# Causal attention: the wide diagonal masks move from TensorE into VectorE's maximum, the narrow ones share one mask product

## The diff under test

Three things change, all in the attention. The maximum's diagonal blocks of 384 and 512 columns (4 of the 12 maximum steps) get no mask product; VectorE adds a mask tile in SBUF to the scores, writes them back in place and takes the maximum, in one call of tensor_tensor_reduce, which waits in an instruction of its own. The maximum's diagonal blocks of 128 columns (4 heads in one buffer) get one mask product of 512 columns ahead of their scores in place of four of 128. The exponential's blocks of 128 columns are packed side by side, with one mask product of 256 columns for a pair of heads in place of two of 128. The diagonal blocks of 256 columns, and the wide ones of the exponential, keep their mask products.

```diff
--- before.py
+++ after.py
@@ -1278,6 +1278,7 @@
         identb = sb("identb", [P, P], BF16)
         mask_f = sb("mask_f", [P, 2, P])
         mask = sb("mask", [P, 2, P], BF16)
+        mask_end = sb("mask_end", [P, 512])
         cs = sb("cs", [P, TILES, 2, ROT])
         negh = sb("negh", [P, TILES])
         xb = sb("xb", [P, TILES, D])
@@ -1392,6 +1393,12 @@
         TAIL_USES = ["o1", "y0", "y1", "out0", "out1"]
         last_slots = batch_slots(BATCH - 1, last=True)
         tail_count = lambda use: last_slots[-1].start + len(last_slots[-1].uses) + TAIL_USES.index(use)
+
+        def pair_scores(pair, size):
+
+            if size > P:
+                return ps2[pair][:, :, 0:size]
+            return ps2[pair][:, 0, 0:2 * size].rearrange("p (h n) -> p h n", h=2)
 
         SETUP = 3
         block = ctx.enter_context(nc.Block())
@@ -1591,7 +1598,7 @@
                 c, i = EXP_STEPS[n]
                 size = 512 - max(0, i - 4 * c) * P
                 act.wait_ge(s2_done, G * (2 * STEPS) + (2 * n + pair) + 1)
-                nc.scalar.activation(prob[(2 * n + pair) % 4][:, :, 0:size], ps2[pair][:, :, 0:size], ACT.Exp, scale=SCORE_SCALE).then_inc(exp_done, 1)
+                nc.scalar.activation(prob[(2 * n + pair) % 4][:, :, 0:size], pair_scores(pair, size), ACT.Exp, scale=SCORE_SCALE).then_inc(exp_done, 1)
 
             def slot(S):
                 for n in range(STEPS):
@@ -1708,12 +1715,16 @@
                         continue
                     unit = FIRST_UNIT[n] + h // g
                     pe.wait_ge(max_done, G * QUAD_UNITS + unit + 1)
+                    scores = ps1[unit % 2][:, 0:g * size].rearrange("p (g n) -> p g n", g=g)
+                    masked_at_once = size == P
+                    if masked_at_once:
+                        nc.tensor.matmul(scores, identb[:], mask[:, 0].unsqueeze(1).broadcast_to([P, g, P]), start=True, stop=False)
                     for k in range(g):
-                        out = ps1[unit % 2][:, k * size:(k + 1) * size]
-                        last = nc.tensor.matmul(out, q1T[t % 2][:, j * P:(j + 1) * P], kT[t][h + k][:, 512 * c:512 * c + size],
-                                                start=True, stop=not diagonal)
-                        if diagonal:
-                            last = nc.tensor.matmul(out[:, size - P:size], identb[:], mask[:, 0], start=False, stop=True)
+                        masked_here = diagonal and size == 256
+                        last = nc.tensor.matmul(scores[:, k], q1T[t % 2][:, j * P:(j + 1) * P], kT[t][h + k][:, 512 * c:512 * c + size],
+                                                start=not masked_at_once, stop=(k == g - 1) if masked_at_once else not masked_here)
+                        if masked_here:
+                            last = nc.tensor.matmul(scores[:, k, size - P:size], identb[:], mask[:, 0], start=False, stop=True)
                     last.then_inc(s1_done, 1)
 
             def exp_step(G, t, n, pair):
@@ -1721,11 +1732,15 @@
                 first = max(512 * c, P * i)
                 size = 512 * (c + 1) - first
                 pe.wait_ge(exp_done, G * (2 * STEPS) + (2 * n + pair) + 1)
+                scores = pair_scores(pair, size)
+                masked_at_once = size == P
+                if masked_at_once:
+                    nc.tensor.matmul(scores, identb[:], mask[:, 1].unsqueeze(1).broadcast_to([P, 2, P]), start=True, stop=False)
                 for h in range(2):
-                    last = nc.tensor.matmul(ps2[pair][:, h, 0:size], kT[t][2 * pair + h][:, i * P:(i + 1) * P], q2T[t % 2][:, first:first + size],
-                                            start=True, stop=(i < 4 * c))
-                    if i >= 4 * c:
-                        last = nc.tensor.matmul(ps2[pair][:, h, 0:P], identb[:], mask[:, 1], start=False, stop=True)
+                    last = nc.tensor.matmul(scores[:, h], kT[t][2 * pair + h][:, i * P:(i + 1) * P], q2T[t % 2][:, first:first + size],
+                                            start=not masked_at_once, stop=(h == 1) if masked_at_once else i < 4 * c)
+                    if i >= 4 * c and not masked_at_once:
+                        last = nc.tensor.matmul(scores[:, h, 0:P], identb[:], mask[:, 1], start=False, stop=True)
                 last.then_inc(s2_done, 1)
 
             def value_step(G, t, n):
@@ -1822,6 +1837,11 @@
                     if h % g:
                         continue
                     unit = FIRST_UNIT[n] + h // g
+                    if size > 256 and P * (j + 1) == 512 * c + size:
+                        wait(dve, s1_done, G * QUAD_UNITS + unit + 1)
+                        scores = ps1[unit % 2][:, 0:size]
+                        nc.vector.tensor_tensor_reduce(scores, scores, mask_end[:, 512 - size:512], 1.0, MASKED, ALU.add, ALU.max, mx[:, c, j, h:h + 1]).then_inc(max_done, 1)
+                        continue
                     dve.wait_ge(s1_done, G * QUAD_UNITS + unit + 1)
                     nc.vector.reduce_max(mx[:, c, j, h:h + g], ps1[unit % 2][:, 0:g * size].rearrange("p (g n) -> p g n", g=g), AX.X).then_inc(max_done, 1)
 
@@ -1900,6 +1920,8 @@
             dve.drain()
             nc.vector.memset(k_rows[:, :, 24:27], 1.0)
             dve.wait_ge(weights_in, 7 * 16)
+            nc.vector.memset(mask_end[:, 0:512 - P], 0.0)
+            nc.vector.tensor_copy(mask_end[:, 512 - P:512], mask_f[:, 0])
             for n, use in enumerate(FIRST_USES[0:first_count("v0")]):
                 consume(use, first_count(use), 0, 0)
                 for h in range(QUAD):
```

## The computation

```
x = x + _L0_attn_a_ref(_layernorm(x), ...)
x = x + _L0_ffn_ref(_layernorm(x), ...)
x = x + _L0_attn_b_ref(_layernorm(x), ...)      # the stage of the change
x = x + _L0_ffn_ref(_layernorm(x), ...)

def _L0_attn_b_ref(x, Wq, bq, Wk, bk, Wv, bv, Wo, bo):
    Q, K, V = proj(Wq, bq), proj(Wk, bk), proj(Wv, bv)      # 16 heads of 8
    Q = _apply_rope(Q, cos, sin)
    K = _apply_rope(K, cos, sin)
    scores = jnp.einsum('bhqd,bhkd->bhqk', Q, K) * (1.0 / jnp.sqrt(hs))
    causal = jnp.tril(jnp.ones((T, T), dtype=bool))
    scores = jnp.where(causal, scores, -10000000000.0)
    att = jax.nn.softmax(scores, axis=-1)
    y = jnp.einsum('bhqk,bhkd->bhqd', att, V)
    return jnp.einsum('bth,oh->bto', y.transpose(0, 2, 1, 3).reshape(B, T, H), Wo) + bo
```

## Baseline

| what | value |
|---|---|
| measured time | 1702.81 us median of 3 (1693.58 to 1706.81) |
| profiled execution, its own time | 1702.03 us, span 1700.2 us |
| TensorE matmuls busy | 1210.8 us (71%), 9390 instructions |
| VectorE busy | 929.9 us (55%), 2091 instructions |
| ScalarE busy | 666.6 us (39%) |
| mean granted TensorE clock | 0.833 |
| attention's matmuls on ps1 and ps2 | from 779 to 1409 us of the span |
| in 900 to 1000 us: PE, DVE, ACT busy | 96.17, 69.22, 66.17 us, granted clock 1.00 |
| mask products of the maxima, L1716 | 512, 99.5 us busy |
| mask products of the exponentials, L1728 | 512, 102.0 us busy |
| maxima, L1826 | 608, 383.0 us busy |

### Its profile

The page is one execution under the profiler, slowest core; times in us unless marked ns, Lnnn a source line. Parts: engine busy times, 40 slices in busy tenths (PEclk is TensorE's granted clock), DMA queues, the critical chain, the costliest instruction groups (busy, mean ns, idle before and its releaser), DMA issues. The chain is left out here.

```text
span 1700.2 us, 26324 instructions
## 1 busy us (share of the span) xinstructions
PE 1210.8 (71%) x9390; PEld 819.7 (48%) x9390; DVE 929.9 (55%) x2091; ACT 666.6 (39%) x1151; POOL 566.8 (33%) x606
## 2 busy tenths in 40 slices
PE   3489698697443976026999989998999994449660
PEld 1268477486343876012344444444444432348660
DVE  4558567565362324256777767666666733523242
ACT  4334344242011433002557656665666672014330
POOL 3522413424145443640043015002400101454445
PEclk8789799797555988556999999998999996569785
DMA  7300100000202332310000010001001002032333
GB/s 277 121 1 2 38 1 8 19 2 25 66 25 90 101 102 83 94 45 13 19 8 8 8 45 8 14 14 40 7 8 32 8 1 66 29 104 89 94 91 92
DMA packets 102688, 80.48 MB, mean 47 GB/s; under 512 B 9120, under 2 KB 93344, under 8 KB 102176
## 3 DMA queue, kind: packets, MB, share of 16 engines
q1 hardware_dynamic: 94368, 61.97, 12.3%
q0 software_dynamic: 8192, 16.79, 3.4%
HBM read 36.52 MB, written 38.01 MB: 44 GB/s over the span
## 5 line engine op out<-in xcount | busy, mean ns | idle before, releaser
L1826 DVE TENSOR_REDUCE att_mx<-att_ps 128x1 f32<-128x512 f32 (+3 forms) x608 | 383.0, 660 | 159.6 <-PE att_ps L1716 114.5
L1594 ACT ACTIVATE att_prob<-att_ps 128x1024 f32<-128x1024 f32 (+3 forms) x384 | 297.6, 810 | 205.3 <-PE att_ps L1728 144.3
L1713 PE MATMUL att_ps<-att_kT,att_q1T 128*128 128x512 bf16 (+3 forms) x768 | 239.0, 341 | 31.8 <-DVE att_mx L1826 12.2
L1725 PE MATMUL att_ps<-att_q2T,att_kT 128*128 128x512 bf16 (+3 forms) x768 | 194.0, 329 | 1.8 <-ACT att_prob L1594 1.2
L979 POOL DMA_INDIRECT moe_fetched<-results,moe_fetch_i x128 | 129.4, 1011 | 124.2 <-DMA results<-moe_ys 63.6
L1713 PEld LDWEIGHTS att_ps<-att_kT,att_q1T 128*128 128x128 bf16 x768 | 74.4, 98 | 197.6 <-DVE att_mx L1826 144.5
L1739 PE MATMUL att_pso<-att_prob,att_v 128*32 128x512 f32 (+3 forms) x1536 | 164.7, 501 | 0.0
L970 POOL DMA_INDIRECT slots<-moe_rows,moe_place_i x128 | 123.6, 965 | 116.4 <-DVE moe_place_i L1208 41.2
L1245 DVE TENSOR_TENSOR moe_hid<-moe_gated,moe_ps_u 128x256 f32<-128x256 f32 (+1 forms) x128 | 62.1, 487 | 176.6 <-ACT moe_gated L1023 138.1
L1489 POOL CAST att_qm_rows<-att_nm 128x32 bf16<-128x32 f32 x48 | 15.6, 325 | 370.2 <-DVE att_nm L1835 366.0
L1728 PE MATMUL att_ps<-att_mask,att_identb 128*128 128x128 bf16 x512 | 102.0, 220 | 0.0
(11 more groups left out here) (269 smaller groups left out, 2459.0 us busy)
## 6 DMA issues: line engine op xcount, KB each, us to landing
slots<-fw_zeros SPq DMA_DIRECT2D x2, 5120.0 KB, 28.5
moe_xs<-slots SPq DMA_DIRECT2D x32, 320.0 KB
results<-moe_ys SPq DMA_DIRECT2D x32, 192.0 KB
moe_xb<-x SPq DMA_DIRECT2D x8, 512.0 KB, 5.1
results<-moe_ys SPq DMA_DIRECT2D x32, 128.0 KB
att_kT<-att_kT_all SPq DMA_DIRECT2D x64, 64.0 KB, 2.0
fw_xb<-in_x SPq DMA_DIRECT2D x16, 128.0 KB, 2.4
fw_xc<-in_x SPq DMA_DIRECT2D x16, 128.0 KB, 2.6
```

Of the source, the lines that this page charges most:

```text
L1594: nc.scalar.activation(prob[(2 * n + pair) % 4][:, :, 0:size], ps2[pair][:, :, 0:size], ACT.Exp, scale=SCORE_SCALE).then_inc(exp_done, 1)
L1713: last = nc.tensor.matmul(out, q1T[t % 2][:, j * P:(j + 1) * P], kT[t][h + k][:, 512 * c:512 * c + size], start=True, stop=not diagonal)
L1725: last = nc.tensor.matmul(ps2[pair][:, h, 0:size], kT[t][2 * pair + h][:, i * P:(i + 1) * P], q2T[t % 2][:, first:first + size], start=Tru ...
L1826: nc.vector.reduce_max(mx[:, c, j, h:h + g], ps1[unit % 2][:, 0:g * size].rearrange("p (g n) -> p g n", g=g), AX.X).then_inc(max_done, 1)
```

## On the chip

New time over old: 1.0053, so slower.

The kernel after takes 1707.35 us (median of 42 runs, 1693.52 to 1717.62) against 1698.21 us of the kernel before beside it (42 runs, 1686.97 to 1710.44). The ratio is 1.0053, with a 95% interval of 1.0037 to 1.0068: about 9 us slower. The profiled execution has a span of 1706.0 us.

What follows compares the result with a forecast made beforehand. TensorE and VectorE were taken to limit the attention in turn. Losses of 0.8 us (512-column steps) and 0.2 us (384) a quad, 1.0 us x 16, made it 16 us slower: 1719 us, 8 times in 10 between 1696 and 1748 us.

Steps and rivals of the forecast that it cites:

- take turns as the limit: Attention: a unit of maximum scores starts only once VectorE has read the unit two before; TensorE limits 384-column steps, VectorE 512-column steps.
- The direction and the range: Whole kernel: slower, 1719 us, 8 times in 10 between 1696 and 1748 us; chance 0.48 of slower by over 1%.
- The sum over the steps: Maximum steps: 0.8 us a quad lost with 512 columns, 0.2 us with 384; 1.0 us x 16 = 16 us slower.
- The removed products: 256 mask products leaving TensorE: at most 256 x 0.05 = 13 us, only where TensorE limits; no net gain in 384-column steps.
- The steps with 384 columns: VectorE would need 4 x 0.66 = 2.64 us against 2.63; with the buffers' hand-over 0.1 us worse each, 0.2 us a quad.
- The calls: VectorE's new masked maximum in the diagonal steps: 0.1 us more each, together with the 384-column steps 1.0 us a quad slower.
- the steps with 512 columns: Two steps of a quad, VectorE the limit: 2 x 4 x 0.1 = 0.8 us a quad lost.
- The call's own cost: VectorE: pass no dearer than a maximum, but probably a second instruction reads the accumulator (tiny operation 181 ns), partly overlapped: 0.1 us more.
- The forecast's rival: Read-out hidden, call costs what a maximum does; 384 steps gain 6 us, hand-overs up to 6 us: 1691 us; no chance given.
- The merged narrow masks: Merged mask products of the narrow blocks on TensorE: they stream the same columns, so save next to nothing.

## Afterwards

### Why the prediction was wrong

The words used here: a slot is one quad of heads, and its twelve steps (0 to 11) are read from the first exponential of one to that of the next. Steady slots are the six of the 16 that repeat to 0.02 us within a profile. A slot has 16 units of the maximum with a diagonal row of 384 or 512 columns, each one call now; the 384 columns fall in steps 1 and 9, the 512 columns in steps 4 and 11.

**The main cause.** The forecast said that TensorE and VectorE take turns as the limit and that the price of VectorE's new call decides, and that was right. The 9 us are that price less what the removed products give back. With the wide diagonal units left without any mask the kernel took 0.9974 of the time before, with VectorE's masked maximum on them it took 1.0053; so the 256 calls cost 0.79%, 13 us, and the 256 mask products that left TensorE gave back 0.26%, 4.4 us. With the wide part of the change alone the kernel took 1.0066 of the time before, with the narrow part alone 1.0001.

**The direction and the range: right.** It was slower, and 1707 us lies between 1696 and 1748 us. The time forecast, 1719 us, was 16 us over the kernel before as it was known then, and the chances leaned towards a loss of more than 1%. Measured were 9 us, 0.53%.

**The sum over the steps: wrong, and this is the step that failed.** The forecast took 1.0 us a quad for the calls and nothing for the removed products, 16 us in all. In the steady slots a slot went from 36.23 to 36.28 us, 0.05 us and not 1.0 us. With no mask on the wide units it took 35.51 us, which splits the two terms:

- The removed products were put at nothing. They gave 0.72 us a slot (36.23 less 35.51). The steps with 384 columns, forecast to gain nothing, became shorter: step 9 went from 2.74 to 2.58 us. The products counted also where the forecast had VectorE as the limit: without them and without the calls step 4, with 512 columns, was 0.27 us shorter (and step 2, whose maxima had no mask, 0.14 us longer). That they had stood in the chain from VectorE's read through TensorE's refill to VectorE's next read is the likely reason, which no run took apart.
- The calls were put at 1.0 us. They cost 0.77 us a slot (36.28 less 35.51). In the steps with 512 columns the forecast of 0.4 us each was about right: 0.42 us in step 11 and 0.29 us in step 4. The steps with 384 columns were forecast 0.1 us longer each; the calls cost nothing there (0.01 us at the most), and 0.17 us in step 10 behind, while step 2 got 0.14 us back.
- Over the whole kernel a call came to 0.05 us on the path, half of its 0.1 us (13 us over 256 calls). The products' gain shrank from the 11.5 us that 16 steady slots would give to 4.4 us, partly in the stretch ahead of the first slot, below.

**The call's own cost: the right number for a wrong reason.** The forecast was 0.1 us more than a plain maximum, from a second instruction for the accumulator that partly overlaps. Four calls of 512 columns took 2.90 us (0.725 us each) where eight plain maxima took 5.01 us (0.626 us each), 0.10 us more. The Trainium skill ("VectorE: DVE Perf Modes", section "Two Vector instructions with no wait between them") says that an operation which also writes out its accumulator is two instructions; the trace agrees, with 256 reads of 142 ns beside 256 passes. But the read is all but hidden: where the scores lay ready the next pass started 0.61 us after the last, and plain maxima follow one another at 0.60 to 0.61 us. By the rows the extra lies in the hand-over. A call started 0.19 us behind the end of its scores, a plain maximum 0.04 us; and a call gave its buffer free 0.75 us after its start, a plain maximum after 0.69 us. With two buffers in turn that makes (0.15 + 0.06) / 2 = 0.10 us a unit, an estimate from these rows. The forecast's rival had the hidden read, and took from it that a call costs what a maximum does; the hand-over is why it did not.

**The opening: left out of the forecast.** Ahead of the first slot a pass of maxima has no exponentials to overlap with. From the first score to the first exponential it grew from 38.2 to 42.2 us, and the first slot from 33.7 to 35.3 us. With the opening alone put back as before, the kernel's ratio fell from 1.0053 to 1.0036 and the opening to 37.5 us, so by the middle values it carries about a third of the loss, though the two intervals overlap. With no wide mask at all, so no dearer call, it still took 40.3 us, and the granted clock of its second half was 0.67, against 0.99 before: about half of the growth came with the calls and half with the fewer products and the lower clock. Why the clock fell stays open. In the kernel after it had been granted in full and was taken back while TensorE waited for VectorE between units, with gaps of up to 0.8 us; but the kernel before kept the full clock with gaps of 0.8 and 1.1 us in the same stretch.

**The merged narrow masks: right.** They were forecast to save next to nothing, as they stream the same columns; alone they gave 1.0001 (0.9978 to 1.0023).

**What stays open.** With the opening of before and the loop of after the kernel is still 1.0036 of before, about 6 us, while the steady slots show a wash. The slots at the loop's turn and those with the next batch's projections differ within one profile (42.6, 43.3 and 45.0 us for the same slot of three turns before), and the stretch behind the last exponential by 2.7 us between profiles, so single profiles do not tell where those microseconds lie.

### What to carry to other kernels

Moving work from the busier engine to the one that takes turns with it is priced step by step, and each step has both sides in it: what leaves the chain of hand-overs can count even where the other engine is the limit, and what the other engine takes on counts less where that engine has slack (here half of the 0.1 us a call). Price a new operation by its hand-over too, not by its length alone: how long behind its input it starts, and how long it holds its buffer. Time a free version of the new operation first; here it showed 0.26% to be won, less than the 0.79% that the real call costs. Price the pass that fills the pipeline by itself: it has no other work to hide the dearer operation, and here TensorE's full clock came and went in it.

### What the runs showed of the hardware

- A masked maximum of 512 columns from PSUM, written back in place, is a pass of 703 ns and an accumulator read of 142 ns. The next pass starts at the read's own start (1287.56) where its scores lie ready, so the pair costs 0.61 us from start to start, against 0.60 to 0.61 us of a plain maximum; the longer distances, up to 0.89 us in the four calls shown, hold waits for TensorE's scores.
- The masked call never started less than 0.19 us behind the end of its scores, while most plain maxima started 0.04 us behind theirs.
- TensorE's granted clock went from 1.00 (801 to 804 us of the span) down to 0.50 (805 to 807), up to 1.00 (808 to 811) and down to 0.50 again (812 to 824) in the opening of the kernel after, that is between 2.4 and 1.2 GHz; no gap between its products ahead of the last fall was longer than 0.8 us. Mask products put back in addition did not hold it (0.76 in the second half of the opening, against 0.99 in the kernel before). The Trainium skill ("TensorE: Matmul & The Clock Gate", section "A second HAM failure mode: psum-queue depth-cycling") describes a kernel whose short idle times between groups of products made the clock swing between its two levels. The trace shows the swing, but not that the idle times made it, as the kernel before held 2.4 GHz with gaps of up to 1.1 us.
